# Where a mixture-of-experts router chooses, ranks and scatters its first groups, and how two stages of a kernel are joined

## The chip, the cores and the metric

The kernel runs on one core of one Trainium2 chip. Times are microseconds of device time for one launch. The core's engines are named as in the profile: PE (TensorE, matrix products), DVE (VectorE), ACT (ScalarE), POOL (GpSimd) and SP (SyncE, which issues most DMAs). The granted clock is the share of full speed that PE was given; full speed is 2.4 GHz and the lower level, 0.50 in the profile, is 1.2 GHz.

## The reference

Four residual layers are applied to 4096 tokens of 256 numbers: an mLSTM cross attention, a feed-forward layer with low-rank additions, a cross attention with 16 heads, and a mixture of experts. The change touches the last one and the joints between all four. Cut to that:

```python
def _L1_ffn_ref(x, router_w, router_b, w1, b1, w2, b2, sw1, sb1, sw2, sb2):
    TOP_K = 2
    B, L, D = x.shape
    E = router_b.shape[0]          # 8
    S = sw1.shape[0]               # 2
    xf = x.reshape(-1, D)
    sh = gelu(jnp.einsum('nd,sdh->snh', xf, sw1) + sb1[:, None, :])
    shared_out = (jnp.einsum('snh,shd->nd', sh, sw2) + sb2.sum(0)) / S
    gates = xf @ router_w + router_b
    topv, topi = jax.lax.top_k(gates, TOP_K)
    probs = jax.nn.softmax(topv, axis=-1)
    comb = jnp.einsum('nke,nk->ne', jax.nn.one_hot(topi, E, dtype=xf.dtype), probs)
    h = gelu(jnp.einsum('nd,edh->enh', xf, w1) + b1[:, None, :])
    y = jnp.einsum('enh,ehd->end', h, w2) + b2[:, None, :]
    moe_out = jnp.einsum('ne,end->nd', comb, y)
    return (shared_out + moe_out).reshape(B, L, D)
...
    x = x + jnp.tanh(g_ffn[1]) * _L1_ffn_ref(_layernorm(x, axis=-1), ...)
```

## The kernel before, in words

The kernel is a sequence of blocks in which each engine has its own stream of instructions and semaphores join the streams: the mLSTM layer in two blocks (gates, heads), the feed-forward layer, the attention, and one block for the mixture of experts. A block ends with a barrier of all engines. Each layer also frees its semaphores at its end: `cleared_semaphores` (L50) registers a second barrier of all engines and a clearing of the semaphores, which POOL does between the two barriers.

The mixture of experts has three parts: `moe_route` (L2357), the experts, and a last part that adds the experts' rows back. `moe_route` does two things at once. It computes one of the two shared experts for all tokens, and it finds out which expert rows each token belongs to and writes the token's normalised row z there, so that the experts later read whole tiles of their own tokens.

The tokens are 32 tiles of 128 and 16 chunks h of two tiles. Per chunk, PE transposes z (`turn`), multiplies by the router's weights (`gates_part`), makes four hidden products (`hidden(h, m)`, m from 0 to 3) and then 24 matmuls of the chunk's result (`output`). ACT rounds and applies gelu; DVE makes the low parts of the split numbers (`turn`, `hidden`), adds the result to x (`output`), and prepares the normalisation of later tiles (`stats_part`, `norm`), for which POOL computes a reciprocal root per four tiles (`rstds`, two instructions). `split_shared` on DVE makes the low half of the shared expert's second weight, for which the first `output` on PE waits.

Routing goes by five groups of tiles: 0 to 3, 4 to 7, 8 to 15, 16 to 23 and 24 to 31. For each group g, DVE's `choose(g)` finds the two best experts of each token and `mark(g)` writes them as zeros and ones into `dr_both`; PE's `rank(g)` counts with the triangle `dr_above` how many earlier tokens chose the same expert; DVE's `rank(g)` turns that into row numbers `dr_pos_i` and announces them by `pos_done`. Then POOL's `scatter(i)` issues two indirect DMAs for tile i, one for each chosen expert, that write the rows into `d_z_rows` in DRAM: 64 of them for the 32 tiles. PE's `gates_part` of a group's first chunk waits until the positions of the group before the last one are out, since groups use two banks in turn.

The order on each engine is written out by hand. On DVE and PE, `choose`, `mark` and `rank` stand at fixed places between the `hidden` steps of the chunks (loops at L2798 and L2928). On POOL the scatters of the first eight tiles stand between the roots of later tiles (L2568). A scatter also waits for a number of gelus, so that it doesn't run ahead of the shared expert:

```python
apart = 5 * place // 2 if group == GROUPS - 1 else place
pool.wait_ge(gelu_hi, KF * (2 * group + 1) + apart if i >= GT else KF + i)
```

Here `place` is the tile's place in its group, KF is 4 (gelus per chunk) and GT is 8. SP's queue, which brings weights, stores and reloads the transposed rows, is a stream of its own beside all this.

Of the kernel before, what the change touches and what calls it, by code (L numbers as in the profile page):

```python
# [7 lines left out]

# [41 lines left out]
def cleared_semaphores(nc, ctx, prefix):  # L50

    used = []
    ctx.callback(nc.all_engine_barrier)
    ctx.callback(nc.clear_and_free_semaphores, used)

    def semaphore(name):
        used.append(nc.alloc_semaphore(prefix + name))
        return used[-1]

    return semaphore  # L60
# [304 lines left out]
def phase_mlstm(nc, x_all, tanh_g, ident, half_neg, passed, kept, src, lora, ctx_in, ctx_t, gate_w, gate_b, ln_scale):  # L365

    B, S, H, J = Mlstm.B, Mlstm.S, Mlstm.H, Mlstm.J
    with ExitStack() as ctx:
# [3 lines left out]
        sem = cleared_semaphores(nc, ctx, "a_")  # L372
# [3 lines left out]
        mlstm_gates(nc, src, x_all, tanh_g, ident, half_neg, ctx_t, gate_w, gate_b, qt_all, rows, lora, first)  # L376
# [4 lines left out]
def mlstm_gates(nc, src, x_all, tanh_g, ident, half_neg, ctx_t, gate_w, gate_b, qt_all, rows, lora, first):  # L381
# [7 lines left out]
    with ExitStack() as ctx:  # L389
# [6 lines left out]
        sem = cleared_semaphores(nc, ctx, "ag_")  # L396
# [31 lines left out]
        block = ctx.enter_context(nc.Block())  # L428
# [269 lines left out]
def mlstm_heads(nc, sem, x_all, tanh_g, ident, half_neg, ctx_in, ctx_t, qt_all, m_dram, tok_all, rows, lora, first):  # L698
# [15 lines left out]
    with ExitStack() as ctx:  # L714
# [45 lines left out]
        block = ctx.enter_context(nc.Block())  # L760
# [298 lines left out]
class AttnInputs:  # L1059
# [9 lines left out]
    def __init__(self, nc, ctx, kept, t):  # L1069
# [13 lines left out]
        self.q_placed, self.k_placed, self.minus_placed = [kept.enter_context(nc.semaphore(f"c_{k}_placed0")) for k in ("q", "k", "minus")]  # L1083
# [17 lines left out]
def phase_lora_ffn(nc, x_all, tanh_g, ident, half_neg, passed, lora, attn):  # L1101
# [11 lines left out]
    with ExitStack() as ctx:  # L1113
# [6 lines left out]
        sem = cleared_semaphores(nc, ctx, "b_")  # L1120
# [45 lines left out]
        block = ctx.enter_context(nc.Block())  # L1166
# [458 lines left out]
def phase_attention(nc, x_all, ident, half_neg, attn, routed):  # L1625
# [17 lines left out]
    with ExitStack() as ctx:  # L1643
# [3 lines left out]
        sem = cleared_semaphores(nc, ctx, "c_")  # L1647
# [67 lines left out]
        block = ctx.enter_context(nc.Block())  # L1715
# [567 lines left out]
def phase_moe(nc, x_all, tanh_g, ident, half_neg, passed, routed, router_w, w1_in, w2_in, b2_in, out):  # L2283
# [6 lines left out]
    with ExitStack() as ctx:  # L2290
# [3 lines left out]
        sem = cleared_semaphores(nc, ctx, "d_")  # L2294
# [30 lines left out]
        block = ctx.enter_context(nc.Block())  # L2325
# [31 lines left out]
def moe_route(nc, S, M, ctx, sem_of, x_all, tanh_g, ident, half_neg, routed, w1_in, w2_in, z_rows, zt_kept):  # L2357
# [167 lines left out]
    def on_gpsimd(pool):  # L2525
# [6 lines left out]
        def scatter(i):  # L2532
# [6 lines left out]
            pool.wait_ge(gelu_hi, KF * (2 * group + 1) + apart if i >= GT else KF + i)  # L2539
# [303 lines left out]
    def on_tensor(pe, turn_experts):  # L2843
# [82 lines left out]
        for r in range(2):  # L2926
            gates_part(r)
# [687 lines left out]
```

## Time and profile before

| what | value |
|---|---|
| median of three runs | 1157.41 us (1155.49 to 1163.19) |
| the profiled execution | 1159.55 us |
| its span, first to last instruction | 1157.8 us |
| mean granted clock of PE over the span | 0.956 |
| PE busy | 1074.6 us |
| DVE busy | 874.8 us |
| POOL busy | 432.6 us |
| mixture of experts, from the trace | from 679.9 us to the end |
| its routing | from 679.9 us to about 835 us |

The profile was taken on one execution; 1159.55 us is that execution's own time, and the span lies inside it. Times in the trace count from the start of the span. "Idle before" in square brackets is how long an engine sat without work before an instruction, with what released it; "issue" there means that the engine waited for nothing that the profile shows.

### The profile page before, as it was taken

Reading aid. Unit: us, or ns where it says so; the run is one execution under the profiler, and the core shown is the slowest. Engines: PE = TensorE matmul, PEld = TensorE weight load, DVE = VectorE, ACT = ScalarE, POOL = GpSimd, SP = SyncE. Lnnn points to the kernel's source line nnn. Section 1 sums busy time; section 2 is a strip of 40 time slices with the busy share of each in tenths; the row PEclk is TensorE's granted clock in tenths of the full one; section 3 lists DMA queues with packets and bytes.
Section 4 is the critical chain, followed back from the end, with each engine's and each line's share of the span. In section 5 each row is a group of like instructions: output and inputs, shape, how many; then the busy total and the mean of one; then the engine's idle time right before and its main releaser. Section 6 shows DMA issues by size and latency. Waiting matters only on the chain. (4 is left out here: it accounts for less than half of the span.)

```text
span 1157.8 us, 27867 instructions
## 1 busy us (share of the span) xinstructions
PE 1074.6 (93%) x9093; PEld 921.1 (80%) x9094; DVE 874.8 (76%) x2128; ACT 684.5 (59%) x1557; POOL 432.6 (37%) x540
## 2 busy tenths in 40 slices
PE   6599988999997899999999879789899999999998
PEld 4266666889896677777777569788889999999998
DVE  8699997866666888888888568548767766765776
ACT  3499985564662666676667653335755655654554
POOL 4178875612302011121201025565366666642000
PEclk9679999999998899999999898779999999999999
DMA  9666631000005346363444037665565555556763
GB/s 322 179 222 217 230 115 56 1 0 0 0 19 112 101 117 116 81 129 83 115 98 81 3 110 265 225 215 193 184 208 179 178 169 173 178 168 204 266 231 132
DMA packets 99575, 164.31 MB, mean 142 GB/s; under 512 B 11884, under 2 KB 72268, under 8 KB 97292
## 3 DMA queue, kind: packets, MB, share of 16 engines
q1 hardware_dynamic: 92284, 144.42, 42.1%
q0 software_dynamic: 6480, 18.23, 4.2%
q8 instruction: 59, 0.97, 0.4%
q10 hardware_dynamic: 704, 0.30, 0.2%
q14 instruction: 48, 0.39, 0.1%
HBM read 103.41 MB, written 33.44 MB: 118 GB/s over the span
## 5 line engine op out<-in xcount | busy, mean ns | idle before, releaser
L1935 DVE TENSOR_REDUCE c_mx<-d_bank 128x2 f32<-128x512 f32 x256 | 164.4, 685 | 15.2 <-PE d_bank L2093 14.7
L1849 ACT ACTIVATE c_probs<-c_t 128x512 f32<-128x512 f32 x248 | 134.7, 598 | 25.8 <-PE c_t L2119 25.1
L3140 POOL DMA_INDIRECT d_y_rows<-d_z,de_to_row x71 | 92.5, 1303 | 76.3 <-DVE d_z L3269 64.9
L3179 ACT ACTIVATE d_g_full<-d_bank,d_e_bias 128x256 f32<-128x256 f32 x128 | 63.3, 494 | 80.9 <-PE d_bank L34 75.4
L1773 POOL CAST c_ct_hi<-c_c_raw 128x512 fp32r<-128x512 f32 x15 | 9.1, 610 | 206.2 <-PE c_misc L34 206.2
L32 PE MATMUL d_bank<-d_w_hi,d_g_hi 128*128 x284 | 81.0, 285 | 0.4 <-issue 0.3
L33 PE MATMUL d_bank<-d_w_lo,d_g_hi 128*128 x284 | 80.5, 283 | 0.0
L34 PE MATMUL d_bank<-d_w_hi,d_g_lo 128*128 x284 | 80.3, 283 | 0.0
L32 PE MATMUL d_bank<-de_zt_hi,d_e_hi 128*128 128x256 f32 x256 | 74.6, 292 | 3.4 <-DVE de_zt_lo L3056 3.4
L32 PE MATMUL d_bank<-d_s_hi,d_g_hi 128*128 128x256 f32 x256 | 76.9, 301 | 0.6 <-issue 0.5
L34 PE MATMUL d_bank<-d_s_hi,d_g_lo 128*128 128x256 f32 x256 | 76.0, 297 | 0.4 <-issue 0.4
L33 PE MATMUL d_bank<-d_s_lo,d_g_hi 128*128 128x256 f32 x256 | 76.0, 297 | 0.1
L33 PE MATMUL d_bank<-de_zt_lo,d_e_hi 128*128 128x256 f32 x256 | 71.8, 280 | 0.0
L34 PE MATMUL d_bank<-de_zt_hi,d_e_lo 128*128 128x256 f32 x256 | 71.6, 280 | 0.0
L2119 PEld LDWEIGHTS c_t<-c_qt,c_kt 50*128 50x128 f32 x496 | 37.6, 188 | 42.0 <-ACT c_probs L1849 20.9
L1504 PE MATMUL b_y<-b_w,b_g_hi 128*128 128x288 f32 x256 | 70.3, 301 | 0.4 <-DVE b_g_lo L1337 0.4
L2131 PE MATMUL c_o<-c_probs,c_va 128*32 128x256 f32 x1024 | 69.4, 389 | 1.0 <-ACT c_probs L1849 1.0
L1505 PE MATMUL b_y<-b_w,b_g_lo 128*128 128x288 f32 x256 | 68.9, 296 | 0.0
L842 ACT ACTIVATE a_decay<-a_mb,a_tok_all 128x256 f32<-128x256 f32 x128 | 63.8, 498 | 7.4 <-POOL a_mb_late L785 6.2
L2119 PE MATMUL c_t<-c_qt,c_kt 50*128 50x256 f32 x496 | 63.3, 334 | 5.1 <-ACT c_probs L1849 4.3
L32 PE MATMUL d_bank<-d_w_hi,d_sw_hi 128*128 128x256 f32 x216 | 64.4, 298 | 3.8 <-issue 3.0
L33 PE MATMUL d_bank<-d_w_hi,d_sw_hi 128*128 128x256 f32 x216 | 63.0, 292 | 4.4 <-issue 4.4
(462 smaller groups left out, 3714.8 us busy)
## 6 DMA issues: line engine op xcount, KB each, us to landing
d_e_raw<-in_w SPq DMA_DIRECT2D x32, 514.0 KB, 4.6
a_mb<-a_maxima SPq DMA_DIRECT2D x15, 1024.0 KB, 6.1
d_w_hi<-d_zt_kept SPq DMA_DIRECT2D x26, 512.0 KB, 3.2
d_z_in<-d_z_rows SPq DMA_DIRECT2D x32, 272.0 KB, 4.7
c_kt<-c_k_hi SPq DMA_DIRECT2D x64, 128.0 KB, 3.1
c_qt<-c_q_hi SPq DMA_DIRECT2D x64, 128.0 KB, 3.6
d_w_lo<-d_y_rows SPq DMA_DIRECT2D x16, 512.0 KB, 4.8
d_zt_kept<-d_w_hi SPq DMA_DIRECT2D x20, 256.0 KB, 2.4
```

The lines of the kernel that those rows point to most:

```text
L32: tensor.matmul(out, lhs_hi, rhs_hi, start=start, stop=False)
L33: tensor.matmul(out, lhs_hi, rhs_lo, start=False, stop=False)
L34: return tensor.matmul(out, lhs_lo, rhs_hi, start=False, stop=stop)
L842: act.activation(decay[:, h % DR, 0:S], mb[u][:, h, :], ACT.Exp, scale=-1.0, bias=tok_all[:, 0, 0, k:k + 1]).then_inc(decay_done, 1)
L1504: pe.matmul(y[t][:, 0:WIDE], g_hi[:, m, cols], w2[:, m, :], start=(m == 0), stop=False)
L1505: return pe.matmul(y[t][:, 0:WIDE], g_lo[:, m, cols], w2[:, m, :], start=False, stop=(m == KF - 1))
L1849: act.activation(probs[h % PR][:], t_bank(n, p, k), ACT.Exp).then_inc(exp_done, 1)
L1935: dve.tensor_reduce(mx[n % 2][:, :, k, p:p + 1], s_ps[h % SB], AX.X, ALU.max).then_inc(max_done, 1)
L2119: mm = pe.matmul(t_bank(n, p, k)[:, i, :], kt[u][rows, p, i * P:(i + 1) * P], qt[u][rows, p, :], start=True, stop=True)
L2131: mm = pe.matmul(o_ps[OSLOT * i:OSLOT * (i + 1), g % 2, :], va[n % R][:, j, h, :], probs[(n * H + h) % PR][:, j, :], start=(j == 0), stop= ...
L3140: pool.indirect_dma_start(y_rows, bass.IndirectOffsetOnAxis(ap=to_row[r][:, t:t + 1], axis=0), ys[r % 2][:, t, :], None).then_inc(stored[r ...
L3179: act.activation(g_full[:, m, :], hid[m][:, 0:TOK], ACT.Gelu, bias=bias[u][:, m:m + 1]).then_inc(gelu_full, 1)
```

## The change

There are five edits.

1. The semaphores of a stage come from a row of free numbers that goes round (`StageSemaphores`), so that a stage's numbers aren't used by the next one. POOL still clears them, but no second barrier surrounds the clearing. The blocks are opened with `no_gpsimd_drain=True`: their end no longer waits until POOL is drained.
2. DVE: `choose(0)` and `mark(0)` move behind `split_shared` and `norm(3)`; `choose(1)` moves from chunk 1 to chunk 2.
3. PE: `rank(0)` to `rank(3)` move behind an `output`, and DVE's `rank(0)` to `rank(3)` to the beginning of chunks 2, 3, 4 and 6. `gates_part(4)`, the first of group 2, moves from chunk 1 to chunk 2.
4. POOL: the 16 scatter DMAs of the first eight tiles go between the reciprocal roots as 6, 6 and 4 instead of 2, 8 and 6.
5. POOL: the scatters of tiles from 8 on wait for eight gelus fewer, which are two chunks.

The diff, cut to its core:

```diff
-def cleared_semaphores(nc, ctx, prefix):
-
-    used = []
-    ctx.callback(nc.all_engine_barrier)
-    ctx.callback(nc.clear_and_free_semaphores, used)
...
+class StageSemaphores:
+    def __init__(self, nc):
+        self.nc, self.free = nc, deque(nc.free_semaphores)
+
+    def give_back(self, used):
+        self.nc.clear_and_free_semaphores([one for _, one in used])
+        self.free.extend(number for number, _ in used)
+
+    def stage(self, ctx, prefix):
+        used = []
+        ctx.callback(self.give_back, used)
...
-        block = ctx.enter_context(nc.Block())
+        block = ctx.enter_context(nc.Block(no_gpsimd_drain=True))
...
-            pool.wait_ge(gelu_hi, KF * (2 * group + 1) + apart if i >= GT else KF + i)
+            pool.wait_ge(gelu_hi, KF * (2 * group - 1) + apart if i >= GT else KF + i)
...
-        EARLY_TILES = {2: range(1, 5), 3: range(5, GT)}
+        EARLY_TILES = {1: range(0, 3), 2: range(3, 6), 3: range(6, GT)}
         for h in range(CHUNKS):
-            if h == 1:
-                scatter(0)
             if PT * (h + 3) < TILES:
                 rstds(h + 3)
-            if 1 < h < 4:
+            if 1 <= h < 4:
                 for i in EARLY_TILES[h]:
                     scatter(i)
...
         turn(4)
+        prepare_biases()
+        hidden(1, 0)
+        split_shared()
+        hidden(1, 1)
+        norm(3)
         choose(0)
         mark(0)
-        prepare_biases()
-        for h in range(1, CHUNKS):
+        turn(5)
+        for m in range(2, KF):
+            hidden(1, m)
+        stats_part(4)
+        output(0)
+        CHOSEN_AT, RANKED_AT = {2: 1, 3: 2, 5: 3, 7: 4}, {(2, 0): 0, (3, 0): 1, (4, 0): 2, (6, 0): 3, (8, 3): 4}
...
+        RANKED_AFTER = {1: 0, 2: 1, 3: 2, 5: 3}
         for h in range(MID):
...
-                    if (h, m) == (1, 2):
-                        rank(0)
-                if 2 < r <= CHUNKS:
+                if r == FIRST_OF[2] // T + 2:
+                    gates_part(r - 2)
+                if 2 < r <= CHUNKS and r != FIRST_OF[2] // T + 1:
                     gates_part(r - 1)
-                if half == (h + 2) // MID and h % 2 == 0 and h >= 2:
-                    rank(h // 2)
             if h >= 1:
                 output(h - 1, (h - 1) % 2)
+            if h in RANKED_AFTER:
+                rank(RANKED_AFTER[h])
```

How the instructions stand on three engines, before and with the change (the line numbers of the changed kernel are some 11 to 15 higher):

PE before, in chunk 1: the last product of `hidden(1, 2)` (on `d_e_hi`), the five counting matmuls of `rank(0)`, and the first of `hidden(1, 3)`.

```order
L34 MATMUL d_bank<-d_e_hi,d_sw_lo 128x256
L2870 MATMUL d_bank<-dr_both,dr_above 128x40
L2872 MATMUL d_bank<-dr_both,dr_above 128x32
L2872 MATMUL d_bank<-dr_both,dr_above 128x24
L2872 MATMUL d_bank<-dr_both,dr_above 128x16
L2872 MATMUL d_bank<-dr_both,dr_above 128x8
L32 MATMUL d_bank<-d_e_hi,d_sw_hi 128x256
```

PE with the change: the last matmul of `output(0)` (on `d_s_hi` and `d_g_lo`), `rank(0)`, and then the transposes of chunk 6 and `hidden(2, 0)`.

```order
L35 MATMUL d_bank<-d_s_hi,d_g_lo 128x256
L2884 MATMUL d_bank<-dr_both,dr_above 128x40
L2886 MATMUL d_bank<-dr_both,dr_above 128x32
L2886 MATMUL d_bank<-dr_both,dr_above 128x24
L2886 MATMUL d_bank<-dr_both,dr_above 128x16
L2886 MATMUL d_bank<-dr_both,dr_above 128x8
L2863 MATMUL d_bank<-ident,dr_z 128x128 x4
L33 MATMUL d_bank<-d_w_hi,d_sw_hi 128x256
```

So `hidden(1, 3)` and the whole of `output(0)` stand ahead of `rank(0)` now, and chunk 2 behind it.

DVE before, from the end of `mark(0)` (L2700) over `prepare_biases`, two `hidden`, `rank(0)` (L2706 to L2712) and `split_shared` (L2775) to `norm(3)` (L2656).

```order
L2700 TENSOR_TENSOR dr_both<-dr_pick 128x32
L2778 TENSOR_SCALAR d_half_tanh<-tanh_g 128x1
L2779 MEMSET dr_zero 128x16
L2666 TENSOR_TENSOR d_g_lo<-d_g_full,d_g_hi 128x256 x2
L2706 TENSOR_TENSOR dr_row<-d_bank,d_count 128x32
L2708 TENSOR_TENSOR d_count<-d_count,d_bank 128x8
L2709 TENSOR_TENSOR dr_row_k<-dr_pick,dr_row 128x64
L2711 TENSOR_REDUCE dr_pos_all<-dr_row_k 128x8
L2712 CAST dr_pos_i<-dr_pos_all 128x8
L2775 TENSOR_TENSOR d_s_lo<-dr_z,d_s_hi 128x1024
L2656 TENSOR_SCALAR dr_z<-x_all,dr_mean_var,dr_rstd 128x256 x4
```

DVE with the change, the same stretch: `turn(4)`, `prepare_biases`, `hidden(1, 0)`, `split_shared` (L2784), `hidden(1, 1)`, `norm(3)` (L2665) and the beginning of `choose(0)` (L2688).

```order
L2670 TENSOR_TENSOR d_w_hi<-d_bank,d_w_hi 128x512
L2787 TENSOR_SCALAR d_half_tanh<-tanh_g 128x1
L2788 MEMSET dr_zero 128x16
L2675 TENSOR_TENSOR d_g_lo<-d_g_full,d_g_hi 128x256
L2784 TENSOR_TENSOR d_s_lo<-dr_z,d_s_hi 128x1024
L2675 TENSOR_TENSOR d_g_lo<-d_g_full,d_g_hi 128x256
L2665 TENSOR_SCALAR dr_z<-x_all,dr_mean_var,dr_rstd 128x256 x4
L2688 TENSOR_TENSOR dr_gates<-d_bank,d_rb 128x32
```

The weight's split moved ahead of `choose(0)`, `mark(0)` and `rank(0)`.

POOL before, in chunks 1 to 3: the reciprocal roots (two rows each, L2528 and L2530) and the scatters (L2542).

```order
L2542 DMA d_z_rows<-d_z,dr_pos_i 39168x272 x2
L2528 TENSOR_SCALAR dr_rstd<-dr_mean_var 128x4
L2530 TENSOR_TENSOR dr_rstd<-dr_rstd,half_neg 128x4
L2528 TENSOR_SCALAR dr_rstd<-dr_mean_var 128x4
L2530 TENSOR_TENSOR dr_rstd<-dr_rstd,half_neg 128x4
L2542 DMA d_z_rows<-d_z,dr_pos_i 39168x272 x8
L2528 TENSOR_SCALAR dr_rstd<-dr_mean_var 128x4
L2530 TENSOR_TENSOR dr_rstd<-dr_rstd,half_neg 128x4
L2542 DMA d_z_rows<-d_z,dr_pos_i 39168x272 x6
L2528 TENSOR_SCALAR dr_rstd<-dr_mean_var 128x4
L2530 TENSOR_TENSOR dr_rstd<-dr_rstd,half_neg 128x4
L2542 DMA d_z_rows<-dr_z,dr_pos_i 39168x272 x48
```

POOL with the change, the same stretch.

```order
L2553 DMA d_z_rows<-d_z,dr_pos_i 39168x272 x6
L2539 TENSOR_SCALAR dr_rstd<-dr_mean_var 128x4
L2541 TENSOR_TENSOR dr_rstd<-dr_rstd,half_neg 128x4
L2553 DMA d_z_rows<-d_z,dr_pos_i 39168x272 x6
L2539 TENSOR_SCALAR dr_rstd<-dr_mean_var 128x4
L2541 TENSOR_TENSOR dr_rstd<-dr_rstd,half_neg 128x4
L2553 DMA d_z_rows<-d_z,dr_pos_i 39168x272 x4
L2539 TENSOR_SCALAR dr_rstd<-dr_mean_var 128x4
L2541 TENSOR_TENSOR dr_rstd<-dr_rstd,half_neg 128x4
L2553 DMA d_z_rows<-dr_z,dr_pos_i 39168x272 x48
```

The 48 scatters of the later tiles have no root between them in either; what spreads them is only the wait for positions and for gelus.

## Rows read from the trace of the kernel before

**Rows 1.** The page, part 1: busy time of the engines.
```profile
PE 1074.6 (93%) x9093; PEld 921.1 (80%) x9094; DVE 874.8 (76%) x2128; ACT 684.5 (59%) x1557; POOL 432.6 (37%) x540
```

**Rows 2.** Busy time by stretch, in routing (columns in the first row).
```profile
core 0: us, PE busy (x) PEld busy (x) DVE busy (x) ACT busy (x) POOL busy (x), PEclk, DMA share, GB/s
688.00:702.00 14.00, 11.30 (x65) 10.83 (x65) 13.27 (x72) 3.10 (x7) 5.47 (x6) 0.63 0.53 185
702.00:715.00 13.00, 13.00 (x119) 13.00 (x118) 10.60 (x32) 6.96 (x17) 5.22 (x6) 1.00 0.66 244
715.00:735.00 20.00, 17.15 (x106) 15.91 (x106) 12.09 (x62) 5.46 (x14) 12.04 (x15) 0.74 0.71 244
740.00:765.00 25.00, 19.88 (x127) 19.78 (x126) 9.62 (x46) 6.57 (x17) 14.72 (x15) 0.73 0.68 237
770.00:785.00 15.00, 11.49 (x78) 11.12 (x77) 8.33 (x24) 6.17 (x14) 9.44 (x11) 0.77 0.55 207
785.00:800.00 15.00, 12.37 (x85) 11.65 (x84) 10.21 (x40) 8.80 (x18) 8.96 (x9) 0.89 0.54 188
```

**Rows 3.** Waits of PE from 678 to 835 us: total, times, longest.
```profile
PE d_bank L33 <- issue: 4.4, 6, 1.7
PE d_bank L2870 <- DVE dr_both L2700: 2.6, 1, 2.6
```

**Rows 4.** Timeline at two stage ends: start, us, engine, line, operation.
```profile
54.44 0.20 ACT L313 ACTIVATE ar_primed<-half_neg 128x1 f32<-128x1 f32 x1
55.82 0.61 SPq L775 DMA_DIRECT2D a_kt<-in_ctx_t  x1
...
678.58 0.28 PE L34 MATMUL d_bank<-d_e_hi,d_sw_lo 128*128 128x256 f32 x1
679.92 0.60 SPq L2474 DMA_DIRECT2D dr_z<-in_w  x1
```

**Rows 5.** Timeline of DVE, chunks 1 and 3 (idle time before and its releaser in brackets).
```profile
688.74 0.65 DVE L2661 TENSOR_TENSOR d_w_hi<-d_bank,d_w_hi 128x512 fp32r<-128x512 f32 x1
689.32 0.17 DVE L2679 TENSOR_TENSOR dr_gates<-d_bank,d_rb 128x32 f32<-128x32 f32 x1
...
691.58 0.19 DVE L2700 TENSOR_TENSOR dr_both<-dr_pick 128x32 bf16<-128x32 f32 x1
...
692.44 0.18 DVE L2706 TENSOR_TENSOR dr_row<-d_bank,d_count 128x32 f32<-128x32 f32 x1
...
693.44 1.22 DVE L2775 TENSOR_TENSOR d_s_lo<-dr_z,d_s_hi 128x1024 fp32r<-128x1024 f32 x1
694.58 1.38 DVE L2656 TENSOR_SCALAR dr_z<-x_all,dr_mean_var,dr_rstd 128x256 f32<-128x256 f32 x4
...
717.35 0.20 DVE L2679 TENSOR_TENSOR dr_gates<-d_bank,d_rb 128x64 f32<-128x64 f32 x1
```

**Rows 6.** Timeline of PE: wait of rank(0), begin of chunk 4, and unexplained gaps.
```profile
691.83 0.21 PE L2870 MATMUL d_bank<-dr_both,dr_above 128*128 128x40 bf16 x1 [2.64 <-DVE dr_both L2700]
...
717.57 0.60 PE L2849 MATMUL d_bank<-ident,dr_z 128*128 128x128 f32 x4
...
744.92 0.28 PE L33 MATMUL d_bank<-d_w_hi,d_sw_hi 128*128 128x256 f32 x1 [0.99 <-issue]
...
750.63 0.37 PE L34 MATMUL d_bank<-d_w_hi,d_sw_lo 128*128 128x256 f32 x1 [0.34 <-issue]
```

**Rows 7.** Timeline of POOL: first and last of ten scatters in one burst, and the next.
```profile
736.21 1.10 POOL L2542 DMA_INDIRECT d_z_rows<-dr_z,dr_pos_i  x1 [0.25 <-DVE dr_pos_i L2712]
...
747.86 0.96 POOL L2542 DMA_INDIRECT d_z_rows<-dr_z,dr_pos_i  x1 [0.30 <-issue]
752.50 1.02 POOL L2542 DMA_INDIRECT d_z_rows<-dr_z,dr_pos_i  x1 [3.68 <-ACT d_g_hi L2596]
```

**Rows 8.** DMA queues from 785 to 800 us: packets, MB, share of the 16 engines.
```profile
q0 software_dynamic: 378, 1.11, 20.0%
q8 instruction: 1, 0.02, 0.4%
```

More of the change, by code:

```diff
@@ L9 @@
+from collections import deque
 from contextlib import ExitStack
@@ L394, in bank @@
             return ctx.enter_context(nc.psum_tensor("ag_" + name, shape, F32))
-        sem = cleared_semaphores(nc, ctx, "ag_")
+        sem = stages.stage(ctx, "ag_")
         gate_raw = sb("gate_raw", [P, 4])
@@ L1164, in halves @@
             return bank[:].rearrange("p (k s) -> p k s", k=2)
-        block = ctx.enter_context(nc.Block())
+        block = ctx.enter_context(nc.Block(no_gpsimd_drain=True))
         pair = slice(G, 2 * G)
@@ L2280, with phase_moe @@
     pass
-def phase_moe(nc, x_all, tanh_g, ident, half_neg, passed, routed, router_w, w1_in, w2_in, b2_in, out):
+def phase_moe(nc, stages, x_all, tanh_g, ident, half_neg, passed, routed, router_w, w1_in, w2_in, b2_in, out):
     S = moe_sizes(x_all, router_w, w2_in)
@@ L2292, in sb @@
             return ctx.enter_context(nc.sbuf_tensor("d_" + name, shape, dt))
-        sem = cleared_semaphores(nc, ctx, "d_")
+        sem = stages.stage(ctx, "d_")
         def same_place(name, shape):
@@ L2795, in on_vector @@
         turn(4)
+        prepare_biases()
[3 more added lines that the diff above has]
+        norm(3)
         choose(0)
         mark(0)
-        prepare_biases()
-        for h in range(1, CHUNKS):
+        turn(5)
[4 more added lines that the diff above has]
+        CHOSEN_AT, RANKED_AT = {2: 1, 3: 2, 5: 3, 7: 4}, {(2, 0): 0, (3, 0): 1, (4, 0): 2, (6, 0): 3, (8, 3): 4}
+        for h in range(2, CHUNKS):
             for m in range(KF):
-                if m == 0 and h >= 2 and 2 * h + 2 < CHUNKS:
+                if m == 0 and 2 * h + 2 < CHUNKS:
                     turn(2 * h + 2)
+                if (h, m) in RANKED_AT:
+                    rank(RANKED_AT[h, m])
                 if m == 2 and 2 * h + 3 < CHUNKS:
                     turn(2 * h + 3)
-                if m == 1 and h >= 2 and PT * (h + 2) < TILES:
+                if m == 1 and PT * (h + 2) < TILES:
                     norm(h + 2)
                 hidden(h, m)
-                if m == 1 and h == 1:
-                    rank(0)
-                    split_shared()
-                    norm(3)
                 if m == 2 and PT * (h + 3) < TILES:
                     stats_part(h + 3)
-                if h % 2 == 1 and (h + 1) // 2 < GROUPS:
-                    if m == 2:
-                        choose((h + 1) // 2)
-                    if m == 3:
-                        mark((h + 1) // 2)
-                if m == (1 if h <= 2 else 3) and h % 2 == 0 and h // 2 < GROUPS:
-                    rank(h // 2)
+                if m == 2 and h in CHOSEN_AT:
+                    choose(CHOSEN_AT[h])
+                if m == 3 and h in CHOSEN_AT:
+                    mark(CHOSEN_AT[h])
                 if (h, m) in SPLITS:
@@ L3540, in flamingo_kernel @@
         passed = ctx.enter_context(nc.semaphore("passed"))
-        common = (nc, x_all, tanh_g, ident, half_neg, passed)
+        placed = [ctx.enter_context(nc.semaphore(f"c_{k}_placed0")) for k in ("q", "k", "minus")]
+        stages = StageSemaphores(nc)
+        common = (nc, stages, x_all, tanh_g, ident, half_neg, passed)
         with ExitStack() as attn_ctx, ExitStack() as lora_ctx:
```

43 lines of the change are left out of this document (21 added, 22 removed).

## The prediction, made before the changed kernel ran

> **What bounds the kernel now.** The first view is the page's table of busy times: PE works 1074.6 of 1157.8 us, more than any other engine [rows 1]. So a gain has to come from the 83 us in which PE does nothing, or from time in which it works at the lower clock. The change touches the joints between stages and the routing, and so the second view is busy time by stretch inside the routing [rows 2]. I read it by one measure: what a stretch lost is its length less PE's busy time multiplied by the granted clock. From 702 to 715 us nothing is lost (13.00 busy, clock 1.00). From 688 to 702 it is 14 - 11.30 x 0.63 = 6.9 us; 715 to 735: 20 - 17.15 x 0.74 = 7.3; 740 to 765: 25 - 19.88 x 0.73 = 10.5; 770 to 785: 6.2; 785 to 800: 4.0. That is 34.9 us in all, and the change aims at these.
>
> The third view, the waits of PE, says what ended the idle time [rows 3]. Only one large wait has a name: rank(0) waits 2.6 us for DVE's dr_both. The largest of the others is put down to "issue": PE had nothing to wait for and yet started late. The timelines of PE and POOL beside each other give a place for these. POOL issues ten scatters in one burst from 736.21 to 748.82 [rows 7]; PE's gaps begin at 743.93 (744.92 less 0.99) and end at 750.63 [rows 6]. So they begin 7.7 us into the burst and end 1.8 us behind it. In all four stretches where I saw such gaps a burst of six or more scatters was under way; where the scatters went by fours with pauses (from 800 us on) there were none. That scatters cause the gaps is thus a reading of coincidence, not shown.
>
> **The change part by part.** Every sum goes against the profiled execution, 1159.55 us (span 1157.8); the median shown is 1157.41, 2.1 lower, and I carry the differences over to the median.
>
> *Joints.* From the last work to the first of the next block takes 1.2 us at one joint (54.64 to 55.82) and 1.1 at another (678.86 to 679.92) [rows 4]; two inner joints and the end of the kernel are of the same kind. Of the two barriers in each, one goes, and POOL clears while the others go on. POOL has no work left at any joint, so the drain that goes was hidden. I count half of 1.1 us at four joints: -2.2, with bounds 0 (the one barrier left takes as long as two) and -4.6 (all of it goes).
>
> *rank(0) and output(0).* Before, PE ends hidden(1, 2) at 689.19 (691.83 less 2.64), waits for mark(0), and its clock then falls, so that 24 matmuls of output(0) run at 0.50. With the change the next matmuls are hidden(1, 3): six at 0.11 us (13.00 us for 119 in the full stretch [rows 2]), to 689.9. Then output(0) waits for split_shared. DVE ends turn(4) at 689.39 [rows 5]; biases and two hidden steps take 0.67 (691.77 to 692.44), the split 1.2: it is done at about 691.0, and PE waits 1.1. Output(0) takes 24 x 0.11 = 2.6, to 693.6. rank(0) waits for DVE's norm(3) (1.38) and choose(0) with mark(0) (689.32 to 691.77, 2.45), done at about 695.0: a wait of 1.4. gates_part(4) is then the next to wait, now for the positions of group 0. On DVE there stand ahead of them turn(5) and turn(6) (0.65 each), two hidden (0.6), stats_part(4) and output(0), and rank(0) (1.0, from 692.44 to 693.44). stats_part and output together I bound by norm's 1.38 and twice that, and take 2.3, which gives 700.2. PE comes there at 697.1: a wait of 3.1, a new one. Old loss 6.9 (2.64 of it waiting, 4.3 slow clock); new loss 1.1 + 1.4 + 3.1 = 5.6, and a wait as long as the last has cost 4.3 of clock before, of which I take half, 2.1. Sum +0.8; bounds -1.3 and +3.0 (none or all of that clock).
>
> *rank(1) to rank(3) behind an output.* These waits don't exist in the trace before. At chunk 4 the output ahead ends at 717.57 [rows 6], and choose(2) begins on DVE only at 717.35 [rows 5]; with eight tiles it can't be shorter than the 2.45 of four. So rank(2) waits about 2.5, rank(1) and rank(3) somewhere between 0 and 2.45: 1.0 and 0.6. Sum +4.1; bounds 0 (DVE, relieved, is earlier) and +7.4. Behind the waiting rank stand the transposes and hidden products of the next chunk; ACT and DVE wait for those.
>
> *The first 16 scatters.* Bursts of 8 and 6 with one root between them become 6, 6 and 4, each ended by a root of 1.3 us and by its wait for DVE. The stretch lost 7.3. If gaps need some seven microseconds of scatters (six take 7.7), most go: I count -5.5, with bounds 0 and -7.3.
>
> *The later 48 scatters.* The hold is looser by two chunks. Before, POOL stops for gelus (3.68 us ahead of 752.50 [rows 7]). Afterwards group 2 and group 3 have only their positions to wait for, and I expect 16 in a row, 16 x 1.29 = 20.7 us each (nine steps from 736.21 to 747.86 take 11.65), while group 4, whose hold rises by ten gelus in four tiles, stays paced. Three disturbed stretches (10.5, 6.2 and 4.0, together 20.7) are replaced by two longer ones. I take them as equal, 0; the bounds are +11.5 and -20.7, worked out below.
>
> A rule of the Trainium skill speaks about this place. The row first: between 785 and 800 us one code packet and 378 packets of POOL's software queue went through the DMA engines [rows 8]. The page "Runtime: NRT & Kernel Launch", section "Instruction fetch mechanics", says that an engine's sequencer fetches its program in blocks over a DMA queue of its own while it runs the block before, and that this is mostly hidden. "DMA: Bandwidth & Descriptors", section "Queues, rings and completion order", says that a DMA engine takes its queues in turn, packet by packet. If the gaps are late code, then by that second rule a code packet waits for a packet or two and not for a whole burst, and a burst of 16 would cost no more than one of 8; the first rule would have no gap at all, against the 6.7 us of gaps in rows 6. That is the second rival below.
>
> *Sum.* -2.2 + 0.8 + 4.1 - 5.5 + 0 = -2.8. From 1159.55 that is 1156.75, and from the median 1154.6.
>
> **The rivals.**
> First, slower: the loosened hold makes the bursts long and PE starves as long as they last. For: the gaps begin 7.7 us into the burst of ten and end 1.8 behind it, so in 20.7 us they would last 14.8 instead of 6.7; idle time of 5.1 (25 - 19.88) grows to 11.3, and with the 5.4 of clock a burst costs 16.7; the hold by gelus, which stopped POOL when PE fell back, is no longer there. Two bursts cost 33.4 instead of 20.7, +12.7, of which I take +11.5, since the third stretch was cheap for its eight scatters. Time 1154.6 + 11.5 = 1166. It decides if groups 2 and 3 both run in one piece while PE is in unrolled code. Against: that third stretch, where eight scatters cost 6.2.
>
> Second, faster: a burst costs one starvation whatever its length, as with one late block. Two bursts at the mean of the three stretches, 6.9 each, make -6.9 of the 20.7; the first 16 scatters give the full -7.3 (1.8 more), and the wait at gates_part(4) costs no clock (2.1 more). 1154.6 - 10.8 = 1144. If no gap is left at all, 1134. For: the slices after 800 us lose nothing although scatters go on.
>
> Third, no gain: the gaps don't hang on how scatters are spread, and the new waits are paid for nothing. Without the -5.5: 1160.
>
> **How the numbers follow.** About 1% (11.6 us) is what a measurement of this kernel tells from no change: below 1145.8 is faster, above 1169.0 slower. My own case, 1148 to 1161, has a chance of 0.38, and all but its tails is within 1%. The first rival has 0.22, of which 0.13 lies above 1169, as two bursts without my rounding and the full waits of the ranks give 1170. The second has 0.30, of which 0.24 lies below 1145.8. The third has 0.10, with 0.02 above. Tails of my own case add 0.02 on either side. Faster 0.26, same 0.57, slower 0.17. The range takes in the first rival with its upper bounds, 1172, and the second down to 1137. The likeliest case alone would be 1148 to 1161.
>
> **What would show it.** In the trace of the changed kernel: joints of about 0.6 us; output(0) at a clock above 0.9; one wait of PE for dr_pos_i of about 3 us near 697 (right step) or none (wrong); waits of rank(1) to rank(3) for dr_both of 4 us in all; no issue gaps between 700 and 735; two long bursts of scatters between about 725 and 775. If these bursts have gaps to their end, the first rival is right; if one short gap each, the second. My forecast is wrong at its base if gaps stand where no scatters are, or if the joints take as long as before.

## The result, and the profile after

The changed kernel takes 1168.12 us (median of 10 runs, 1165.84 to 1174.6) against 1156.48 us before (10 runs, 1152.85 to 1163.19). The ratio is 1.0102 with a 95% interval of 1.0076 to 1.0129: about 1% slower. The forecast, by its sum, was 1154.6 us, a little faster; the change went the other way. The time is near that of the first rival, 1166, and inside the stated range of 1137 to 1172.

The profiled executions differ by less than the medians: 1163.94 us (span 1162.1) after against 1159.55 (span 1157.8) before. The reason lies in front of the routing and is shown with the joints below. PE does the same work in the longer span:

```profile
PE 1074.6 (92%) x9093; PEld 924.2 (80%) x9094; DVE 874.7 (75%) x2128; ACT 685.4 (59%) x1557; POOL 431.2 (37%) x540
```

From the first matmul of the router to the transpose of the experts' second tile it is 841.50 - 680.30 = 161.2 us before and 846.20 - 672.00 = 174.2 after: routing became 13.0 us longer. Where, busy time by stretch of the changed kernel shows (columns as in [rows 2]):

```profile
690.00:706.00 16.00, 13.84 (x72) 13.82 (x73) 9.32 (x44) 2.34 (x6) 10.82 (x12) 0.57 0.77 266
710.00:735.00 25.00, 21.40 (x189) 21.00 (x188) 20.98 (x105) 10.07 (x24) 15.96 (x18) 1.00 0.77 265
735.00:776.00 41.00, 24.42 (x127) 23.04 (x128) 7.37 (x21) 6.41 (x16) 25.14 (x26) 0.63 0.47 168
776.00:790.00 14.00, 14.00 (x110) 13.95 (x109) 12.25 (x59) 10.16 (x24) 3.58 (x4) 0.85 0.52 175
790.00:806.00 16.00, 11.12 (x63) 9.67 (x62) 10.18 (x33) 4.83 (x11) 9.28 (x10) 0.83 0.52 187
806.00:835.00 29.00, 29.00 (x239) 29.00 (x238) 22.18 (x69) 19.53 (x48) 3.75 (x4) 0.98 0.67 228
```

By the prediction's measure (length less busy time times clock) these lose 8.1, 3.6, 25.6, 2.1, 6.8 and 0.6 us, 46.8 in all, where the five stretches before lost 34.9 [rows 2]. One stretch stands out: 735 to 776 us. The timeline of POOL shows what runs there. These are the first and last scatters of two runs of 16, and the first of a run of 12:

```profile
726.73 1.09 POOL L2553 DMA_INDIRECT d_z_rows<-dr_z,dr_pos_i  x1 [0.20 <-issue]
...
746.51 0.96 POOL L2553 DMA_INDIRECT d_z_rows<-dr_z,dr_pos_i  x1 [0.30 <-issue]
752.70 0.96 POOL L2553 DMA_INDIRECT d_z_rows<-dr_z,dr_pos_i  x1 [5.23 <-DVE dr_pos_i L2721]
...
771.73 0.96 POOL L2553 DMA_INDIRECT d_z_rows<-dr_z,dr_pos_i  x1 [0.30 <-issue]
785.50 0.96 POOL L2553 DMA_INDIRECT d_z_rows<-dr_z,dr_pos_i  x1 [12.81 <-DVE dr_pos_i L2721]
```

What released POOL is now the positions (dr_pos_i) each time, and no longer a gelu (d_g_hi), as it was at 752.50 before [rows 7]: the hold has no effect any more in groups 2 and 3, and in group 4 it stops only the last four scatters. The waits of PE from 678 to 835 us show both the gaps and the new waits (total, times, longest):

```profile
PE d_bank L2884 <- DVE dr_both L2709: 5.8, 2, 3.0
PE d_bank L35 <- issue: 4.6, 7, 1.0
PE d_bank L33 <- issue: 4.4, 6, 1.1
PE d_bank L34 <- issue: 4.2, 6, 1.3
PE d_bank L33 <- ACT d_g_hi L2605: 3.5, 1, 3.5
PE d_bank L2875 <- DVE dr_pos_i L2721: 3.0, 1, 3.0
```

The first and the last row are the new waits of rank(2) and rank(3) and of gates_part(4). The "issue" rows are the gaps under the long runs. In the timeline of all engines one sees that not only PE is held there:

```profile
734.00 0.28 PE L35 MATMUL d_bank<-d_s_hi,d_g_lo 128*128 128x256 f32 x1
...
739.79 0.37 PE L33 MATMUL d_bank<-d_w_hi,d_sw_hi 128*128 128x256 f32 x1 [1.06 <-issue]
...
742.64 0.37 PE L34 MATMUL d_bank<-d_w_hi,d_sw_hi 128*128 128x256 f32 x1 [0.82 <-issue]
...
749.76 0.75 DVE L2680 SCALAR_TENSOR_TENSOR x_all<-d_bank,d_half_tanh,x_all 128x512 f32<-128x512 f32 x1 [12.58 <-remote]
749.92 0.60 ACT L2597 ACTIVATE d_w_hi<-d_bank 128x512 fp32r<-128x512 f32 x1 [17.25 <-remote]
```

The matmul at 734.00 is the last of output(4). DVE's output(4) (L2680) waits for nothing else, and yet starts at 749.76. ACT starts at 749.92, in the same moment, 2.3 us behind the end of the last scatter of the run (747.47). The shown releaser, "remote", is only the profile's word for a signal that it can't assign. The trace's record of the semaphores shows which it was: the increment that belongs to the matmul ending at 734.27 is recorded at 749.74, and that of the transposes ending at 738.73, for which ACT waits, at 749.90. From 600 to 670 us, where POOL issues no DMA, PE's increments are recorded 0.01 us behind the end of their matmul. So DVE and ACT waited for signals of PE that were up to 15.5 us late. As the profile models the ends of matmuls, it stays open whether the results were late too or only the signals.

### The profile page after: what moved, and what is told of

Its sections match the earlier page's. It is cut to its first block and busy times, and to the rows that moved or that the text cites. A ratio compares the mean times of both kernels' runs of the same rounds, so it can differ in the third digit from the quotient of the medians.

```text
span 1162.1 us, 27835 instructions
## 1 busy us (share of the span) xinstructions
PE 1074.6 (92%) x9093; PEld 924.2 (80%) x9094; DVE 874.7 (75%) x2128; ACT 685.4 (59%) x1557; POOL 431.2 (37%) x540
## 5 line engine op out<-in xcount | busy, mean ns | idle before, releaser
L2130 PEld LDWEIGHTS c_t<-c_qt,c_kt 50*128 50x128 f32 x496 | 37.4, 186 | 42.4 <-ACT c_probs L1860 20.7
L33 PE MATMUL d_bank<-d_w_hi,d_sw_hi 128*128 128x256 f32 x216 | 64.9, 300 | 5.2 <-ACT d_g_hi L2605 3.5
L35 PE MATMUL d_bank<-d_w_hi,d_sw_lo 128*128 128x256 f32 x216 | 63.8, 295 | 2.6 <-issue 2.6
```

What stands on the lines that cost most here:

```text
L33: tensor.matmul(out, lhs_hi, rhs_hi, start=start, stop=False)
L35: return tensor.matmul(out, lhs_lo, rhs_hi, start=False, stop=stop)
L2130: mm = pe.matmul(t_bank(n, p, k)[:, i, :], kt[u][rows, p, i * P:(i + 1) * P], qt[u][rows, p, :], start=True, stop=True)
```

## The experiments

Two theories stood against each other. Theory A: the looser hold lets the scatters go out in long runs, and a long run holds up PE. Theory B: the new order on DVE and PE costs the time. All ratios are against the kernel before, with 95% intervals.

**One edit undone, one edit alone.** First the changed kernel with the old hold.

```diff
-            pool.wait_ge(gelu_hi, KF * (2 * group - 1) + apart if i >= GT else KF + i)
+            pool.wait_ge(gelu_hi, KF * (2 * group + 1) + apart if i >= GT else KF + i)
```

> The changed kernel with one edit undone: tiles from 8 on wait for gelus as before (2*group+1). Theory A (the looser hold makes two bursts of 16 scatters, and PE starves under them): the bursts break up, the loss behind chunk 4 goes, the time falls by some 13 us, to about 1155, a little below the kernel before. Rival B (the new order on DVE and PE costs it: the wait for dr_pos_i at gates_part(4) and the waits of the ranks): the time stays near 1166.

Measured: 1153.94 us, ratio 0.9989 (0.9968 to 1.001). The loss is gone. The reverse, the kernel before with only the looser hold:

> The kernel before with nothing but the looser hold (2*group-1). Theory A: bursts of 16 as in the changed kernel and 8 to 14 us slower than before, some 1165 to 1170. Rival B: within 3 us of before.

Measured: 1173.77 us, ratio 1.0151 (1.0116 to 1.0186). So this one edit costs 1.5% by itself, more than the whole change. Theory B is out as the cause of the loss. The waits of PE (678 to 835 us) have more "issue" gaps in this kernel than in the changed one:

```profile
PE d_bank L34 <- issue: 10.5, 10, 2.2
PE d_bank L32 <- issue: 6.7, 13, 1.7
PE d_bank L33 <- issue: 5.9, 7, 1.7
```

**The joints alone.** The kernel before with `StageSemaphores` and `no_gpsimd_drain=True`, and nothing of the routing's edits.

> The kernel before with only the joints of the change (semaphores that go round, no second barrier, no drain). The trace of the changed kernel is 6 to 8 us ahead before routing begins. If the joints do all of that: 1148 to 1151. By the prediction's term, 2.2 us: 1154. The part of the lead that is of the execution and not of the joints shows in the stretches without an edit.

Measured: 1154.74 us, ratio 0.9986 (0.9964 to 1.0008), 1.6 us less by the ratio and not told from none. In the traces three joints got shorter by 0.7 us each. In the changed kernel ACT's idle time at the second block is 0.52 and PE's at the third and fourth joint 1.71 and 0.77; before it was 1.20, 2.42 and 1.44 at the same places:

```profile
53.11 0.51 ACT L853 ACTIVATE a_decay<-a_mb,a_tok_all 128x256 f32<-128x256 f32 x1 [0.52 <-PEq L400]
...
352.20 0.51 PE L2104 MATMUL d_bank<-c_kt,c_qt 48*128 48x256 f32 x4 [1.71 <-PEq L1124]
...
672.00 0.39 PE L2875 MATMUL d_bank<-d_rw_both,d_e_hi 128*128 128x16 f32 x2 [0.77 <-DVEq L2793]
```

The lead of the changed kernel before routing (8.3 us at 672.00 against 680.30) is thus mostly not of the joints. The kernel with only the looser hold, which has the old joints, reaches the first matmul of the attention at 351.40, the kernel before at 356.68. The profiled execution of before thus came 5.3 us late to the attention, in work that no edit touches; 2.9 of these stand already at the second block (55.84 against 52.93 for ACT's first instruction there).

**Spacing by gelus.** The changed kernel, with every tile of a group held two gelus behind the one ahead.

```diff
-            apart = 5 * place // 2 if group == GROUPS - 1 else place
-            pool.wait_ge(gelu_hi, KF * (2 * group - 1) + apart if i >= GT else KF + i)
+            apart = 5 * place // 2 if group == GROUPS - 1 else 2 * place
+            pool.wait_ge(gelu_hi, KF * 2 * group + apart if i >= GT else KF + i)
```

> The changed kernel with the scatters of tiles from 8 on spaced: tile number p of group g waits for 8*g + 2*p gelus (2.5*p in the last group), so that two scatters (2.5 us) go out about every two gelus (4.2 us). Theory A: no long burst is left, PE's gaps without a releaser go, as does the slow clock behind them: 1168 - 13 and a good part of the 20 us that the later stretches lost before, some 1135 to 1145. Rival C (gaps are not made by bursts but stand at certain places of the code): 1153 to 1158, with gaps as before.

Measured: 1154.94 us, ratio 1.0003 (0.9978 to 1.0027). My expectation failed, and by the number alone rival C would hold. But the timeline shows that the spacing was not reached. The positions come so late that the gelus of several tiles are there already, and runs of 10, 4, 12 and 18 scatters formed. The gaps stand in the runs of 10, 12 and 18. A threshold that is passed before its turn comes spaces nothing, and so the question stayed open.

**Breaks that can't be skipped.** Small operations of POOL behind every fourth scatter, with results that nobody reads:

```diff
                                         None).then_inc(scattered[2 * i // TILES], 16)
+            if i >= GT and i % 2 == 1:
+                for k in range(2):
+                    at = PT * (1 + 2 * (i // 2) + k)
+                    pool.tensor_tensor(spare[:, at:at + PT], spare[:, 0:PT], half_neg[:, 0:PT], ALU.pow)
```

> The changed kernel (looser hold) with a pause on POOL behind every fourth scatter of the tiles from 8 on: two small power operations of 1.05 us, whose result nobody reads. POOL's work grows by some 26 us, off PE's path. Theory A (a long run of scatters without a break starves PE): no run is longer than four, the gaps without a releaser go and the time falls below both kernels, to 1135 to 1147. Rival D (what counts is how many scatters go out per chunk of work, not the breaks): gaps remain, 1155 to 1168.

Measured: 1150.39 us, ratio 0.9967 (0.9946 to 0.9987). By stretch (columns as in [rows 2]):

```profile
735.00:765.00 30.00, 27.93 (x250) 27.69 (x250) 21.04 (x98) 15.75 (x37) 25.50 (x25) 1.00 0.79 268
765.00:800.00 35.00, 33.51 (x279) 33.11 (x277) 28.93 (x104) 20.76 (x49) 29.98 (x29) 1.00 0.73 249
800.00:820.00 20.00, 4.49 (x36) 4.29 (x36) 7.51 (x12) 8.05 (x16) 17.11 (x17) 0.71 0.22 78
```

The clock is at 1.00 from 735 to 800 us, and PE loses 2.1 and 1.5 us there, where the changed kernel lost 25.6 from 735 to 776 alone. This is theory A as far as the gaps go. But the time falls by far less than the gaps, and the last row says why: PE stands still. The waits of PE from 690 to 835 us name it:

```profile
PE d_bank L3090 <- DMA d_z_in<-d_z_rows: 19.9, 2, 18.6
...
PE d_bank L33 <- issue: 0.2, 1, 0.2
```

Only 0.2 us of "issue" is left, and PE waits 18.6 us for the experts' first rows: SP loads them only once all scatters have landed, and the last is issued at 817.66. A term that my expectation did not have is now the bound. The same pauses with the old hold:

> The same pauses in the changed kernel with the old hold. Theory A: as with the looser hold, or a few us better: 1135 to 1147; the scatters end later, some 10 us, near 815 to 825, and could delay the experts' first load. Rival D: 1150 to 1156, as the old hold alone.

Measured: 1150.89 us, ratio 0.9977 (0.9956 to 0.9998), with a wait of 17.1 us for the first rows. With breaks, the hold by gelus makes no difference that shows. Then the pauses behind every eighth scatter (`i % 4 == 3`):

> The changed kernel (looser hold) with the pause of two power operations behind every eighth scatter only. Theory A with gaps that begin some 7 us into a run: a run of eight takes 10 us, so gaps of 3 to 5 us at the end of each, between the two others: 1148 to 1160. If a pause of 2 us does not clear what has piled up: as without pauses, 1162 to 1168.

Measured: 1146.88 us, ratio 0.9938 (0.9918 to 0.9957), a little below what I expected: gaps of 0.3 to 1.1 us, 6.0 in all, came back at the end of three runs, but the scatters end at 803.4, and PE waits only 1.0 us for the first rows.

**Shorter breaks.** One power operation behind every fourth scatter, half the pause:

> The changed kernel with one power operation (1.05 us) behind every fourth scatter of the tiles from 8 on, half of the pause that freed PE of its gaps but let it wait 17 to 19 us for the experts' first rows. Theory A with 'a break of 1.3 us is enough': no gaps, the last scatter some 13 us earlier (about 806), PE's wait for the first rows about 6 us, and 1136 to 1141. If the pause is too short: gaps come back, 1145 to 1160.

Measured: 1139.14 us, ratio 0.9888 (0.9856 to 0.992), 1.1% faster than before and the lowest median of all. A break on POOL's timeline, and below it the waits of PE, 690 to 835 us:

```profile
748.27 0.96 POOL L2554 DMA_INDIRECT d_z_rows<-dr_z,dr_pos_i  x1 [0.30 <-issue]
749.26 1.04 POOL L2559 TENSOR_TENSOR dr_spare<-dr_spare,half_neg 128x4 f32<-128x4 f32 x1
750.51 1.04 POOL L2554 DMA_INDIRECT d_z_rows<-dr_z,dr_pos_i  x1 [0.20 <-issue]
```

```profile
PE d_bank L3090 <- DMA d_z_in<-d_z_rows: 9.3, 2, 8.3
PE d_bank L2890 <- DVE dr_both L2715: 5.1, 3, 2.9
PE d_bank L2881 <- DVE dr_pos_i L2727: 3.0, 1, 3.0
```

Between two scatters there are 1.28 us of break instead of 0.30, and no "issue" row is left among the largest. The last scatter is issued at 808.58, and the wait for the first rows halves to 8.3. The same break behind every sixth scatter (`i % 3 == 2`):

> The same with one power operation behind every sixth scatter. The runs of six take 7.6 us, just what the gaps before needed to begin: by theory A few or no gaps, the last scatter at about 800 and 1133 to 1142; if what piles up is not cleared by 1.3 us, 1148 to 1162.

Measured: 1156.27 us, ratio 1.0028 (1.0006 to 1.0051). It has the gaps again, and the clock falls with them:

```profile
735.00:765.00 30.00, 22.13 (x171) 20.73 (x171) 12.62 (x55) 8.66 (x20) 23.95 (x25) 0.91 0.67 235
...
PE d_bank L33 <- issue: 5.9, 4, 4.1
```

Four scatters and a break of 1.28 us go well; six and the same break don't. Two readings are left: a run of six is too long, or 1.47 us per scatter in the mean is too fast where 1.56 is not. The runs of eight with the long break (1.51 us in the mean, 6.0 us of gaps) lie between the two. It is taken up below.

**Length of a run, or rate.** Three kernels on the changed one's base were made to tell these apart. One small operation of POOL (0.25 us) behind every second scatter:

```diff
+            if i >= GT:
+                at = PT * (1 + i)
+                pool.tensor_scalar(spare[:, at:at + PT], spare[:, 0:PT], LN_EPS, None, ALU.add)
```

> The changed kernel (looser hold) with one small POOL operation (128x4, 0.25 us) behind every second scatter of the tiles from 8 on: runs of two, some 1.37 us per scatter in the mean. If the length of a run without a break decides: no gaps, 1136 to 1145. If the mean rate decides (1.56 us per scatter is free of gaps, 1.47 is not): gaps, more than with runs of six, 1156 to 1166.

Measured: 1156.85 us, ratio 1.0017 (0.9991 to 1.0042). Two cycles on POOL, and PE's stretch:

```profile
743.04 1.05 POOL L2554 DMA_INDIRECT d_z_rows<-dr_z,dr_pos_i  x1 [0.17 <-issue]
...
745.80 1.05 POOL L2554 DMA_INDIRECT d_z_rows<-dr_z,dr_pos_i  x1 [0.17 <-issue]
```

```profile
735.00:765.00 30.00, 22.94 (x129) 21.75 (x130) 8.52 (x26) 7.19 (x18) 21.50 (x29) 0.66 0.54 194
```

No run is longer than two, and PE loses 14.9 of 30 us. So the length of a run is not what decides; at 1.38 us per scatter (745.80 - 743.04 for two) the gaps come all the same. The same operation behind every scatter:

> The same small operation behind every single scatter: runs of one, some 1.47 us per scatter, the mean rate of the runs of six with breaks of 1.28 us. Length: no gaps, 1134 to 1143. Rate: gaps as with runs of six, 1150 to 1158.

Measured: 1140.58 us, ratio 0.9898 (0.987 to 0.9926), among the fastest.

```profile
741.16 1.04 POOL L2554 DMA_INDIRECT d_z_rows<-dr_z,dr_pos_i  x1 [0.17 <-issue]
...
756.09 1.15 POOL L2554 DMA_INDIRECT d_z_rows<-dr_z,dr_pos_i  x1 [0.17 <-issue]
```

```profile
735.00:765.00 30.00, 26.72 (x235) 26.05 (x234) 18.39 (x73) 14.97 (x34) 25.92 (x40) 1.00 0.81 272
765.00:800.00 35.00, 32.70 (x271) 32.30 (x269) 28.70 (x104) 18.23 (x43) 30.71 (x43) 1.00 0.76 247
```

Ten scatters in 14.93 us are 1.49 each. One gap of 0.46 us is left, and the clock stays at 1.00; the other 5 us lost here are waits with names, such as 2.0 us for a gelu. The time is in the range that I had given to "length", but the kernel before this one shows it can't be that. The kernel was to run at 1.47 us per scatter and ran at 1.49, so what I expected of "rate" at 1.47 wasn't put to the test. Last, three power operations behind every twelfth scatter (`(i - GT) % 6 == 5`):

> The changed kernel with three power operations (3.1 us) behind every twelfth scatter of the tiles from 8 on: runs of twelve, some 1.53 us per scatter in the mean, nearly the rate of the runs of four that are free of gaps. Length: gaps from some 8 us into each run on, 1150 to 1163. Rate: few gaps or none, 1138 to 1147.

Measured: 1157.39 us, ratio 1.003 (1.001 to 1.005).

```profile
735.00:765.00 30.00, 18.16 (x126) 17.47 (x125) 9.40 (x47) 7.09 (x17) 24.40 (x26) 0.78 0.60 207
```

The mean rate is low enough (1.52 from the 13th to the 25th scatter), and yet gaps stand towards the end of the runs. So neither the length of a run nor the mean rate decides alone. What fits all of them is something that piles up while POOL issues faster than about one scatter in 1.5 us, and drains when it issues more slowly (1.5 is an estimate from the periods of 1.49, nearly free of gaps, and 1.47, not free). By this, four scatters and a break end each cycle with nothing left over, runs of six or two leave something over each time, and a run of twelve is past the limit before its break comes. This is a reading made after these runs, and none was made to test it.

What piles up is not simply the transfers, as the DMA packets of the same traces show. In the changed kernel the last five scatters of the first run, whose issue ends from 742.41 to 747.47, had each landed 1.1 us later, at 743.53 to 748.57, while PE's gaps went on to 749.72. In the nearly gap-free kernel with a small operation behind every scatter, landings came up to 5.5 us behind. What does go with the gaps is how late PE's increments are. From 735 to 800 us they are 0.5 to 1.3 us late in the mean in the kernels that have at most 4.6 us of gaps (breaks behind every fourth scatter, or behind each), 3.3 in the one with the operation behind every second scatter and 4.4 in the changed kernel. These means are rough, since some increments are missing in the traces.

**The new order, beside equal breaks.** The kernel before with the new joints, the looser hold and the short break behind every fourth scatter of all tiles; DVE, PE and the first 16 scatters stand in the old order. In the kernel with the new order the first 16 have no such breaks, only the roots.

> The kernel before with the joints of the change, the looser hold, and one power operation behind every fourth scatter of all tiles: the old order on DVE and PE, and the old places of the first 16 scatters. If the new order of choosing and ranking is worth something, this is slower than the kernel with the same pauses and the new order, by 2 to 6 us; if the new waits of the ranks cost as much as they save, within 2 us of it.

Measured: 1140.71 us, ratio 0.9899 (0.9872 to 0.9926), within 2 us of the new order. The end hides a difference, though, since both wait over 8 us for the first rows (8.7 here). By stretch, first this kernel and then the one with the new order and the breaks from tile 8 on:

```profile
690.00:706.00 16.00, 15.35 (x138) 15.26 (x136) 15.62 (x64) 7.79 (x18) 5.49 (x7) 1.00 0.81 281
706.00:735.00 29.00, 26.35 (x225) 25.31 (x224) 20.27 (x103) 12.07 (x29) 24.30 (x26) 1.00 0.73 250
```

```profile
690.00:706.00 16.00, 12.19 (x74) 11.82 (x73) 12.33 (x56) 4.45 (x10) 8.85 (x11) 0.73 0.78 261
706.00:735.00 29.00, 26.13 (x203) 25.88 (x202) 20.96 (x89) 11.06 (x25) 15.24 (x17) 0.85 0.61 217
```

The old order loses 0.7 and 2.7 us there, the new one 7.1 and 6.8: the new order with its places of the first scatters costs PE 10.5 us in this stretch, by its waits and by the clock that falls behind them. From 735 to 800 us it is the other way: the old order loses 9.7 us there and the new one 3.1. Of the old order's loss up to 820 us, 4.6 are "issue" gaps, in four pieces, so that a break behind every fourth scatter doesn't remove every gap. In these two kernels the difference is slack, as the scatters end at about the same time (last issue at 806.13 and 808.58).

**A run late in the routing.** The changed kernel with the old hold, and all scatters of the last group held to gelu 44.

```diff
+            pool.wait_ge(gelu_hi, KF * 11 if group == GROUPS - 1 else KF * (2 * group + 1) + apart if i >= GT else KF + i)
```

> The changed kernel with the old hold, and all 16 scatters of the last group held to the gelu 44, so that they go out in one run while PE is in the loop over the late chunks (from chunk 10 on). Theory A1 (a run of scatters starves PE wherever it is): gaps in the loop, from some 8 us into that run to its end, and a time some 8 to 12 us above the old hold's. Theory A2 (only straight code that has to be fetched starves): no gap under that run, and 1148 to 1156.

Measured: 1160.01 us, ratio 1.0059 (1.0036 to 1.0082). The 16 scatters ran from 787.7 to 808.5, and the gaps stood from 799.6 to 810.6, where the kernel before has none: a run makes gaps also where there were none. The time by itself doesn't decide between A1 and A2. The loop over the late chunks is written out when the program is built, so PE was in straight code all the same. But from 799 to 811 us no code packet went through the DMA engines; the next came at 823.9, and the gaps had ended without it. That speaks against A2.

**Waiting for the landing.** The changed kernel without the power operations; before every second tile POOL waits until all scatters so far have landed.

```diff
+            if i >= GT and i % 2 == 0:
+                pool.wait_ge(scattered[(2 * i - 1) // TILES], 16 * TOP * ((i - 1) % (TILES // 2) + 1))
```

> The changed kernel (looser hold, no power operations); before every second tile from tile 8 on, POOL waits until all scatters issued so far have landed. Theory E (what piles up are scatters that were issued and have not been carried out): the breaks take as long as four scatters need to land, nothing piles up, no gaps of PE without a releaser, and 1136 to 1148. Theory F (it is POOL's writing of the scatters itself, and the transfers keep up): all four have landed shortly after the last is issued, the breaks are under 1 us, the gaps stay and the time is 1155 to 1168.

Measured: 1157.68 us, ratio 1.0031 (1.0011 to 1.0051); the time that I expected was missed. There are no gaps in the runs, as theory E has it, though POOL has no added operations here. But the last scatter is issued at 822.15 and PE waits 20.1 us for the first rows. What a break now takes, POOL's timeline shows:

```profile
755.57 0.96 POOL L2555 DMA_INDIRECT d_z_rows<-dr_z,dr_pos_i  x1 [0.30 <-issue]
760.82 0.97 POOL L2555 DMA_INDIRECT d_z_rows<-dr_z,dr_pos_i  x1 [4.29 <-DMA d_z_rows<-dr_z,dr_pos_i]
```

The wait is 4.3 us here and 2.2 to 5.8 elsewhere; the last packet of the fourth scatter landed 3.0 us behind its end on POOL. The Trainium skill says of such transfers ("Perfetto Trace Analysis", section "DMA Instruction — SWDGE (GPSIMD)") that the end which the profiler shows is the end of writing the descriptors and not of the transfer; this row agrees. The breaks were longer than theory F expected. But landings came up to 4.9 us late in this kernel without any gap, and only 1.1 us late under the gaps of the changed kernel, so that scatters not yet carried out, theory E's cause, don't make them by themselves. That it is POOL's issuing itself, as in theory F, fits both kernels and is not shown.

## Why the prediction was wrong, point by point

- **The joints**, -2.2: right in kind and size. Three of them got 0.7 us shorter each; alone they gave -1.6 us, with an interval that holds 0 as well.
- **rank(0) and output(0)**, +0.8: of the three new waits one came, with 3.0 us at gates_part(4) where 3.1 was forecast. Those forecast at output(0) and rank(0), 1.1 and 1.4, did not come; the clock at output(0) was 1.00. The slow clock behind the one wait, of which I took half, came in full (0.50 from 692.2 to 705 us). Wait and clock together cost 8.9 us, 0.8 of it ahead of 690 us, against 6.9 before: +2.0, inside the bounds. Two errors of opposite sign partly cancelled here.
- **rank(1) to rank(3)**, +4.1: measured 5.8, with 2.87 at rank(2) (forecast 2.5), 2.96 at rank(3) (forecast 0.6) and none at rank(1) (forecast 1.0). The total lies inside the bounds.
- **The first 16 scatters**, -5.5: right in direction, and with -7.3 at its bound. No gaps are left between 700 and 735 us; the 3.6 us lost from 710 to 735 are rank(2)'s wait and the first 0.7 us of rank(3)'s. No run undid this edit alone.
- **The later 48 scatters**, taken as 0: this is the step that failed. Three disturbed stretches and two longer ones were taken as equal, without a row that said so. The two runs of 16 came as forecast; the stretch from 735 to 776 us, where both cost PE its time, lost 25.6 us, and 2.1 more were lost to the slow clock behind it. The last group, which I had expected to be paced, went out in a run of 12 as well, and the stretch there lost 6.8. Together that is 34.5 us, and 32.3 without the part of rank(3)'s wait in it, instead of 20.7: +11.6. The mechanism that the first rival names, a hold that no longer stops POOL when PE falls back, is what undoing that one edit showed. That its price of +11.5 was met so closely is luck: its two runs cost 25.5 us and not 33.4, and a third, which it didn't have, made up for that. The row at hand, with gaps to the end of the burst of ten, had spoken for that rival.
- **The second rival** fell with the same runs: the gaps last to 2 or 3 us behind the end of each run of 16. The prediction tied it to late code and to the packet by packet order that the Trainium skill's page "DMA: Bandwidth & Descriptors" describes (section "Queues, rings and completion order"). In the first run of 16 no code was late: from 735 to 750 us only these kinds of packets moved in the changed kernel (packets, MB, share of the 16 engines):

```profile
q0 software_dynamic: 584, 1.69, 29.0%
q1 hardware_dynamic: 382, 1.37, 25.6%
```

The kind "instruction" of [rows 8] is missing, up to 767 us, and yet PE was busy without a gap from 749.9 to 763.

Over all of the routing, stretch by stretch and by the same measure, the changed kernel loses 54.5 us and the one before 40.2. The difference of 14.3 is near the 13.0 by which routing got longer. Some 4 us of it are a slow clock between 674 and 681 us, and kernels with the old order (the looser hold alone, the old order with breaks) show a slow clock at that place too. The net of the medians is +11.6.

What stays open is how the issuing of scatters holds up the other engines. The runs show its conditions (a rate of issue above one scatter in about 1.5 us, in the long runs for some seven to twelve microseconds) and its end (2 to 3 us behind the run). The traces show that DVE and ACT then wait for late signals of PE, that PE goes on without a new code packet and that, in the changed kernel, the transfers keep up while the gaps last. Why PE's signals come late, and why PE itself starts late with nothing to wait for, was not separated. Every execution on record has its span and clock recorded, and no run shows what the recording adds to this.

## What to carry to other kernels

A wait that looks like a mere delay can be a governor: the hold by gelus tied POOL's scatters to PE's progress, and loosening it cost 1.5% by itself, though POOL, busy for 37% of the span, only got its work done earlier. Where an engine shows idle time with no releaser, lay the DMA issues of the other engines beside it before looking for a dependency; then pace the issuer itself, since a threshold on others' progress can already be passed, as in the spacing by gelus here. And when such gaps go, look for the next bound at once: here the end of the scatters held PE for 8 to 20 us in four of the kernels with breaks, so that the shortest pause that works, and not the safest, was the fastest (1139 and 1141 us, 1.1% and 1.0% below the kernel before).

## What the runs showed of the hardware that was not expected

- Indirect scatters of 128 rows that POOL issued every 1.27 us held up PE, DVE and ACT after some six to ten of them. In that state PE started a matmul or two every 1.4 us (739.79, 741.22, 742.64 in the changed kernel).
- PE's semaphore increments came up to 15.5 us behind the shown end of their matmuls in that state (734.27 to 749.74); away from POOL's DMAs it was 0.01 us.
- A tenth of a microsecond decided: 1.49 us per scatter left PE at a granted clock of 1.00 from 735 to 800 us, 1.38 us per scatter let it fall to 0.66 in the first 30 us of that.
- The scatters' transfers landed 1.1 us behind the shown end of their issue at the earliest, and up to 4.9 us behind it in the kernel that waits for the landing.
